# In an expert's loop VectorE takes the low half of a weight piece between the gate-up product and the low half of that product

**Profile.** How to read it: one execution, slowest core, us unless ns; L and a number is a source line. 1 busy time by engine, 2 the same in 40 slices (tenths; PEclk the granted TensorE clock), 3 DMA queues, 4 the chain that set the end, 5 groups by cost and what they waited for, 6 DMA issues and landing times. The chain is left out here.

```text
span 1014.8 us, 21177 instructions
## 1 busy us (share of the span) xinstructions
PE 934.1 (92%) x7748; PEld 615.5 (61%) x7749; DVE 651.1 (64%) x1272; ACT 538.2 (53%) x857; POOL 140.2 (14%) x165
## 2 busy tenths in 40 slices
PE   5999987999999999999999999999999949976796
PEld 4545534776676666676677667667754438852453
DVE  5388694756765555765566665665667766677773
ACT  3676775456554554564556555645653122235674
POOL 0000102020111010111022012102207700002000
PEclk9999997999999999999999999999999979987998
DMA  8770738578776666766667767866886600000001
GB/s 292 258 240 2 271 130 229 204 234 265 231 246 205 194 211 216 240 236 217 194 228 264 250 200 234 262 207 224 261 256 198 168 9 0 1 0 1 1 21 63
DMA packets 164883, 181.76 MB, mean 179 GB/s; under 512 B 54610, under 2 KB 132434, under 8 KB 164851
## 3 DMA queue, kind: packets, MB, share of 16 engines
q1 hardware_dynamic: 152338, 147.35, 44.9%
q0 software_dynamic: 9808, 32.12, 9.9%
q10 hardware_dynamic: 2704, 1.87, 0.6%
HBM read 155.09 MB, written 14.68 MB: 167 GB/s over the span
## 5 line engine op out<-in xcount | busy, mean ns | idle before, releaser
L1090 DVE SCALAR_TENSOR_TENSOR w_lo<-raw_first,w_hi 128x1024 f16<-128x1024 f32 x144 | 172.5, 1222 | 77.9 <-ACT w_hi L581 77.9
L848 PE MATMUL pa<-x,w_hi 128*128 128x256 f16 (+2 forms) x576 | 171.5, 298 | 7.6 <-DVE between L1097 5.0
L849 PE MATMUL pa<-x,w_hi 128*128 128x256 f16 (+2 forms) x576 | 171.3, 297 | 0.0
L850 PE MATMUL pa<-x,w_lo 128*128 128x256 f16 (+2 forms) x576 | 171.2, 297 | 0.0
L848 PE MATMUL pb<-x,w_hi 128*128 128x256 f16 (+2 forms) x576 | 170.6, 296 | 0.0
L850 PE MATMUL pb<-x,w_lo 128*128 128x256 f16 (+2 forms) x576 | 170.6, 296 | 0.0
L849 PE MATMUL pb<-x,w_hi 128*128 128x256 f16 (+2 forms) x576 | 170.6, 296 | 0.0
L581 ACT ACTIVATE w_hi<-raw_first 128x1024 f16<-128x1024 f32 x144 | 147.7, 1049 | 2.5 <-DMA raw_first<-in_gate_up 2.5
L589 ACT CAST early<-between 128x320 f16<-128x320 f32 (+1 forms) x144 | 68.4, 475 | 148.3 <-DVE between L1097 148.3
L1090 DVE SCALAR_TENSOR_TENSOR w_lo<-raw_last,w_hi 128x1024 f16<-128x1024 f32 x72 | 88.2, 1225 | 73.2 <-ACT w_hi L581 73.2
L1102 DVE TENSOR_TENSOR early<-between,early 128x320 f16<-128x320 f32 (+1 forms) x144 | 74.0, 514 | 74.1 <-ACT early L589 74.0
(11 more groups left out here) (273 smaller groups left out, 1615.5 us busy)
## 6 DMA issues: line engine op xcount, KB each, us to landing
raw_first<-in_gate_up SPq DMA_DIRECT2D x96, 512.0 KB, 4.7
raw_last<-in_gate_up SPq DMA_DIRECT2D x32, 512.0 KB, 4.2
raw_first<-in_down SPq DMA_DIRECT2D x32, 512.0 KB, 4.5
raw_last<-in_down SPq DMA_DIRECT2D x32, 512.0 KB, 3.6
chunks<-in_f SPq DMA_DIRECT2D x16, 704.0 KB, 4.8
slot_y<-chunks POOLq DMA_DIRECT2D x16, 512.0 KB, 3.2
chunks<-in_f SPq DMA_DIRECT2D x6, 768.0 KB, 4.8
raw_first<-in_sgate SPq DMA_DIRECT2D x6, 512.0 KB, 5.6
```

What stands on the lines that cost most here:

```text
L848: T.matmul(out, hi_a, hi_b, start=first, stop=False, **flags)
L849: T.matmul(out, hi_a, lo_b, start=False, stop=False, **flags)
L850: return T.matmul(out, lo_a, hi_b, start=False, stop=last, **flags)
L1090: V.scalar_tensor_tensor(w_lo[:, j % RING, c], raw[j % RING][:, c], W_SCALE, w_hi[:, j % RING, c], ALU.mult, ALU.subtract).then_inc(split_ ...
```

**Starting point.**

| | us |
|---|---|
| median of 3 runs | 1019.28 (1013.74 to 1027.17) |
| the profiled execution's own time | 1016.47 |
| its span, first to last instruction | 1014.8 |
| TensorE busy | 934.1 (92%) |
| VectorE busy | 651.1 (64%) |
| ScalarE busy | 538.2 (53%) |
| GpSimd busy | 140.2 (14%) |

**Task.**

```
gu = einsum('th,ehi->eti', x, gate_up_proj)      # 16 experts, 512 -> 2 x 1024
gate, up = split(gu)
h = silu(gate) * up
expert_out = einsum('eti,eih->eth', h, down_proj) # 1024 -> 512
routed = sum over each token's 4 experts, weighted
shared = (silu(x @ shared_gate_w) * (x @ shared_up_w)) @ shared_down_w
```

**Patch.** VectorE's loop over m is written in another order. The low half of a weight piece that stood at the end of block m now stands in block m + 1, behind `hidden(m + 1)` and ahead of `hidden_low(m + 1)`. No instruction is added or removed on any engine, and no other engine's order changes.

```
             def unit(U, n, beside):
                 for m in range(FH):
                     hidden(U, m, n)
+                    if 1 <= m <= len(HALVES) - AHEAD:
+                        lo(U, *HALVES[m - 1 + AHEAD])
                     hidden_low(U, m, n)
                     beside(m)
-                    if m + AHEAD < len(HALVES):
-                        lo(U, *HALVES[m + AHEAD])
```

**Effect.** The changed kernel takes **1008.89 us** in the median (1007.56 to 1010.88, 4 runs) against 1019.28 (1013.74 to 1027.17). The prediction was 1010, in a range of 1004 to 1019. The profiled execution took 1008.28, its span is 1006.7.

The account below looks back on a forecast made before the run. TensorE was taken as the bound, paced in eight narrow units by VectorE-ScalarE hand-overs. Terms: -8.0 there, 0 in the last unit, giving 1008.5 from the profile or 1011.3 from the median; 1010 named, range 1004 to 1019.

Parts of the forecast that it names:

- The bound and the ring: Narrow routed units: VectorE-ScalarE hand-overs of 3.11 us per block pace TensorE's 2.62; cutting them saves 1.0 each, 8.0 in all.
- The new ring's steps: ScalarE's own order, `silu` to `hidden` to `hidden_high` to `hi` to next `silu`: 2.31 us per block, below TensorE's 2.62.
- The rival "no gain": Narrow blocks stay at 3.1 us because hand-overs grow by more than 0.31: 1016.5 or 1019 us, chance 15%.
- `lo` later in wide units: In wide units `lo` and SyncE's reload behind it come 1.7 us later, covered by five halves of lead: cost zero.
- The slower rival: In eight wide units the late `lo` starves the reload, up to 1.7 us each: 1022 us, chance 5%.
- `hidden_low` later: `hidden_low` comes 1.14 us later, but TensorE reads it only in the down products: cost zero.
- The last unit: Last unit, where GpSimd's 32 gathers are the bound: change of 0 taken as the middle, ends -1.9 and +1.9 us.
- the prediction's own sign: Wrong on the tail if last unit's start to last add-back, 61.8 us, moves by more than 2 us.
- The extra hold by the first `lo`: Last unit: the first `lo` now falls on gather 1 at about 763.4, costing up to 1.2 us more.
- the rule on the port: Skill page on SBUF: whoever starts first holds the port for its whole instruction, so gather 9 should have delayed `lo`.
- the new order breaks the lock and moves them with TensorE's pace: Last unit: five `lo` costing gathers 1.2 us each would meet them at random, cost half, and give back 3.0.
- the rival "more gain": Last unit's gathers leave their lock and miss most `lo`, 3 us beyond the forecast: 1005.5 us, chance 15%.

Follow-up runs that it names:

- wide_before: The kernel before the change, with the few-tokens flag never set, so TensorE computes 320 columns for all sixteen experts: 1079.38 us, one run.
- wide_after: The changed kernel with the few-tokens flag never set, so all sixteen experts take 320 columns: 1074.15 us, one run.
- high_thrice: The changed kernel, with ScalarE making the high half of the product three times in routed units: narrow units 31.9 us, wide ones 39.68.
- later: The changed kernel with every low half another block later, the last one behind the loop: 1007.21 us, one run.
- routed_only: The kernel before with the new order in the sixteen routed units only, old order in the last unit: 1011.29 us, ratio 0.9898.
- last_only: The kernel before with the new order in the last unit only, old order in the routed units: 1016.30 us, ratio 0.9966.
- after_again: The changed kernel measured once more without any edit: median 1007.02 us against 1019.70 before, ratio 0.9883.
- old_quarters: The changed kernel with the old order in the last unit and its low halves cut in four: gather 0 to gather 31 takes 49.3 us.
- lo_quarters: The changed kernel with each low half in the last unit cut into four instructions: median 1006.20 us, ratio 0.9858.

**Why the prediction was right, point by point.**

**The bound and the ring: right.** Forecast 1.0 per narrow unit and 8.0 in all, measured 1.05 and 8.4. The new ring's steps came out as read: `silu` to `hidden` 0.47, to `hidden_high` 0.52, to `hi` 0.37. The rival "no gain" needed hand-overs 0.31 longer; they did not grow. wide_before, wide_after and high_thrice show the rule itself: a loss stands exactly where a ring is longer than TensorE's block.

**`lo` later in wide units: right.** Forecast 1.7 later and free; it is 1.7 later and free. The slower rival fell, and later shows that one more block would begin to cost in narrow units.

**`hidden_low` later: right.** No wait of TensorE in the down products.

**The last unit: what holds the gathers right, how the order acts on them wrong.** Forecast 0 with ends of -1.9 and +1.9. The new order's profiles give -2.1 to -5.0 against 61.4 to 61.8 (before, routed_only, wide_before), leaving aside the kernels with other edits in the routed loop; last_only's timing gives -3.5. By the prediction's own sign, a distance to the last add-back that moves by more than 2 us, the term was wrong. The forecast priced the old pattern rightly: five gathers are held for 1.2, and two periods are locked. Two steps failed.

First, it took a gather that starts "just ahead of a `lo`" as held by it. In all profiles the full hold stands only where an add-back runs when the gather starts, and behind `hidden` there is none. The extra hold by the first `lo` did not come in full: it cost 0.24 in the changed kernel (gather 1 at 758.11 took 1.19, not 2), and no gather of after_again near it took over 1.13. By the same rows gather 9 of the earlier trace rows was not first, as the prediction says where it sets the rule on the port beside it: an add-back was under way. The rows that bear on who starts first are those at 775.51 and 779.83, where the gather starts 0.05 ahead of `lo` and neither waits.

Second, "the new order breaks the lock and moves them with TensorE's pace". The lock stays and the period falls from 5.09 to 4.32: from gather 9 to gather 21 the kernel before takes 20.4 us (774.29 to 794.68), the changed one 17.9 (769.26 to 787.15). That is 2.5 of the 3.1 by which the gathers' whole row is shorter. The middle between "locks again in full" and "half" had no term for VectorE's shorter block, which the wait of 0.69 ahead of `hidden_low` shows already in the trace of before. What came was nearer to the rival "more gain", with 15%, and not for its reason.

**The total: near, in part by luck.** The two profiles differ by 8.2 against a forecast of 8.0, but this is -8.4 - 2.1 with +2.3 of start-up and first unit, which vary from run to run. The 1010 also lies halfway between two bases; from the median of before alone the forecast was 1011.3. Between medians the change gives 10.4 and 12.7, by the ratios 11.0 and 11.9. The sum by parts, 8.4 and 2 to 5, is what holds.

**A pause that no step had.** In the changed kernel's profile TensorE waits 0.7 us in the last unit for `hidden(2)`, which stands behind an add-back whose gather landed late. It cost nothing, as TensorE doesn't set that unit's end, and was absent in after_again; last_only has 1.2 of it.

**What to carry to other kernels.**

A loss of a third of a microsecond in a wait list can be a ring: add up the hand-overs from one instruction back to the same instruction of the next block, and compare that sum with the bounding engine's time per block; busy shares don't show it. To cut a ring, put the long independent instruction behind the one that another engine waits for, and then follow everything that hung on it, here SyncE's reload and GpSimd's gathers. Where a loop holds up a slow queue, their periods can lock. Then read which instruction of the loop stands just before the one that holds, and how long the loop's block is: both set what the queue loses, and a change of order moves both.

**What the runs showed of the hardware that I had not expected.**

A GpSimd gather is held not by one VectorE instruction only but, at times, through back-to-back ones with two SBUF inputs: 2.03 over a `lo` and its neighbour, 2.36 over four quarter-size ones, against 0.95 alone. Whether a `lo` holds a gather that starts just ahead of it depends on what runs before: 2.15 behind an add-back, 0.95 behind an instruction that reads PSUM. Cutting a long one into parts did not shorten the row of gathers here (old_quarters 49.3 against 47.6 to 48.9, lo_quarters 43.5 against 43.4 and 44.5). A store moved 3.1 us earlier, into a stretch where weights are loading, landed 2.4 us slower.
